# A vision tower's tokeniser: one float32r matmul a tile in place of two bfloat16 ones, patches in four streamed row blocks, segment sums every fifth group

## The chip, the cores and the metric

The kernel runs on one core of a Trainium2 chip. The metric is the time of one execution on the device in microseconds (us); a group of runs is told by its median.

## The reference

128 images of 3 x 128 x 128 are processed. For each pixel a 3x3 convolution gives 196 logits, whose largest one is the pixel's segment; each segment's pixels are pooled by a softmax of a score, and the 196 pooled colours of an image become 196 tokens. They go through a causal linear attention and a mixture of 8 experts. Only the first part is touched by the change.

```
logits = conv(img, conv_w) + conv_b          # 3x3 taps, 3 planes -> 196 channels
labels = argmax(logits, axis=1)              # one of 196 for each pixel
masks  = labels == arange(196)
score  = sum_c masked[c] * score_w[c];  attn = softmax(score) over the pixels
pooled = sum over the pixels of masked * attn
h = (pooled @ embed_w + embed_b) * present
h = h + attention(layernorm(h));  h = h + experts(layernorm(h))
```

## The kernel before

**A round and its groups.** The program is unrolled: 128 rounds, one an image, and four more for what trails. A round has 65 groups, numbered k: 63 of two tiles, then two of one tile. A tile is 128 pixels on the partitions by 196 logits. In a round the image's pixels are labelled while the tokens of the four images before it go through attention and experts, one stage a round. Which piece of that work stands behind which group is set by three tables, `PE_AT`, `ACT_AT` and `DVE_AT`, one for each engine; nothing else orders them but the semaphores.

**The ring of five.** For group k, TensorE (PE) makes the logits in one of five PSUM banks (`pe_logits`); VectorE (DVE) takes the negated maximum of each pixel (`dve_group`, L410); ScalarE (ACT) turns the logits into a one-hot row by an exponential whose argument is 0 at the maximum and hugely negative elsewhere (`act_group`, L458), except for the seven groups of `BY_DVE`, which DVE does (L414). PE makes the logits of group k + 5 only when the one-hot rows of group k are out of the bank. So behind group k, PE's order is: logits of k + 5, then any sums, then what `PE_AT` puts at k.

**The logits.** The products need more than bfloat16's bits. The image is split into three bfloat16 parts and the weights into three; twelve planes (nine parts and three repeated) by nine taps fill 108 rows of the contraction, two rows of ones carry the bias. Two matmuls a tile, with weights `wA` (L329) and `wB` (L330), add up to the logits. The patch tile is the stationary operand: for each of them 128 columns of patches are loaded, here a column of the image, with a stride of one padded row.

**The patches.** GpSimd (POOL) splits the image (`pool_split`, L270 to L273), SyncE (SP) writes the planes padded to DRAM and reads them back nine times shifted (`sp_patches`, L224: 36 transfers an image, each of 12 rows of 8,320 bytes), into one of two whole-image buffers.

**The sums.** Every 13 groups (`BATCH`), PE adds the last 26 tiles to the segment sums (`pe_sums`, L341): the features of the pixels (32 columns, `fs`) are stationary and the one-hot rows moving, in turn on four strips of 32 columns of the array. Each tile's pixels must have their features on the same partitions. The one-hot ring `RING` has 26 places.

**Other names.** L968 are the experts' matmuls, eight groups a round (`PE_AT["experts"]`), read by DVE two times each (`dve_mix`, L986 and L984); L802/L803 the attention's scores, L818 to L820 its sums, L926 the router, L860/L861/L850 output and gate. L358 (`pe_top`) spreads the score maxima. `pool_z` is the token's normalisation, `pool_features` makes `fs`.

## Time and profile before

| what | value |
|---|---|
| median of 3 runs | 6833.38 us (6831.39 to 6838.25) |
| the profiled execution's own time | 6843.14 us |
| its span, first to last instruction | 6841.3 us |
| PE, DVE, ACT, POOL busy | 93%, 87%, 80%, 43% |
| moved by DMA | 569.35 MB, 83 GB/s |
| granted clock of TensorE, mean | 0.995 |

The profile is of one execution. "PE" is its matmuls, whose ends are modelled and which overlap, so that 93% busy is more than the engine's real load; "PEld" are its weight loads, whose starts show the real cadence. The whole program is 128 nearly equal rounds, so one round in the middle stands for all; the one shown begins at 2124.48 us, with the maxima of group 0, and the next begins at 2176.76 us.

### The profile page before, as it was taken

The page shows a single profiled execution, that of the slowest core. Times are in us where ns is not written, and L with a number is a line of the kernel's source. Part 1 is how long each engine was busy: PE and PEld are TensorE (multiplying, and loading weights), DVE is VectorE, ACT ScalarE, POOL GpSimd, SP SyncE. Part 2 cuts the span into 40 slices and gives each one's busy share as a digit, 9 for nine tenths or more (in the row PEclk, how much of TensorE's full clock was granted, in tenths as well). Part 3 has the DMA queues.
Part 4 walks back from the last instruction along what each step waited for, and adds up shares of the span by engine and source line. Part 5 has one row for each costly group of instructions (what it writes and reads, how often), then busy time and mean ns, then how long its engine had stood idle before and what let it go on. Part 6 is the DMA issues. An engine that isn't in the chain of part 4 may idle for free.

```text
span 6841.3 us, 173249 instructions
## 1 busy us (share of the span) xinstructions
PE 6373.3 (93%) x62762; PEld 5056.7 (74%) x62762; DVE 5923.9 (87%) x14883; ACT 5451.6 (80%) x16385; POOL 2923.2 (43%) x5791
## 2 busy tenths in 40 slices
PE   5999999999999999999999999999999999999997
PEld 4777777777777777777777777777777777777774
DVE  6888888888888888888888888888888888888884
ACT  5888888888888888888888888888888888888883
POOL 4444444444444444444444444444444444444441
PEclk9999999999999999999999999999999999999998
DMA  3333333333333333333333333333333333333330
GB/s 98 92 79 86 89 83 81 88 88 80 84 89 85 81 86 88 83 81 89 89 79 84 89 85 81 86 89 81 82 89 88 79 85 88 85 81 87 89 79 6
DMA packets 394353, 569.35 MB, mean 83 GB/s; under 512 B 261027, under 2 KB 338202, under 8 KB 338203
## 3 DMA queue, kind: packets, MB, share of 16 engines
q1 hardware_dynamic: 393499, 558.28, 31.5%
q8 instruction: 498, 8.16, 0.5%
q14 instruction: 356, 2.92, 0.1%
HBM read 487.62 MB, written 70.40 MB: 82 GB/s over the span
## 4 chain that ended last, share of the span: by engine, by line
PE 59%; ACT 29%; DVE 8%; issue 3%; SPq 0%; POOL 0%; DMA 0%; DVEq 0%; POOLq 0%
ACT onehot L458 26%; PE psum L968 18%; PE psum L329 13%; PE psum L330 10%; PE psum L341 8%; PE psum L802 4%; DVE negmx L410 2%; ACT expx L784 2%; DVE mixa L986 1%; PE psum L819 1%; PE psum L820 1%; PE psum L803 1%; DVE onehot L414 1%; DVE qk L789 1%; PE psum L818 1%
## 5 line engine op out<-in xcount | busy, mean ns | idle before, releaser
L458 ACT ACTIVATE onehot<-psum,negmx 128x196 bf16<-128x196 f32 x14592 | 5058.0, 470 | 977.5 <-DVE negmx L410 963.4
L410 DVE TENSOR_REDUCE negmx<-psum 128x2 f32<-128x392 f32 (+1 forms) x8320 | 4280.9, 554 | 201.8 <-PE psum L330 157.9
L329 PE MATMUL psum<-wA,patches 128*128 128x196 bf16 x16384 | 3373.1, 260 | 355.3 <-ACT onehot L458 247.2
L329 PEld LDWEIGHTS psum<-wA,patches 128*128 128x128 bf16 x16384 | 2494.1, 152 | 949.8 <-ACT onehot L458 636.5
L330 PE MATMUL psum<-wB,patches 128*128 128x196 bf16 x16384 | 3172.3, 248 | 0.0
L330 PEld LDWEIGHTS psum<-wB,patches 128*128 128x128 bf16 x16384 | 2568.9, 157 | 171.7 <-issue 170.3
L968 PE MATMUL psum<-wff,xT 128*98 128x384 f32 x4096 | 1540.0, 499 | 18.9 <-DVE mixb L986 12.9
L993 POOL TENSOR_TENSOR outb<-mixa,mixb 98x192 f32<-98x192 f32 x256 | 151.6, 592 | 2220.2 <-DVE mixb L986 1491.5
L968 PEld LDWEIGHTS psum<-wff,xT 128*98 128x98 f32 x4096 | 598.8, 166 | 388.5 <-issue 330.0
L341 PE MATMUL psum<-onehot,fs 128*32 128x196 bf16 x16384 | 630.4, 283 | 0.4 <-ACT onehot L458 0.3
L341 PEld LDWEIGHTS psum<-onehot,fs 128*32 128x32 bf16 x16384 | 517.5, 207 | 69.5 <-ACT onehot L458 0.9
L283 POOL TENSOR_TENSOR feat<-xin,feat 128x384 f32<-128x384 f32 x128 | 127.8, 999 | 996.3 <-ACT feat L449 996.2
L986 DVE SCALAR_TENSOR_TENSOR mixa<-psum,wt,mixa 98x192 f32<-98x192 f32 x768 | 318.1, 414 | 267.4 <-PE psum L968 267.1
L414 DVE SCALAR_TENSOR_TENSOR onehot<-psum,negmx 128x392 bf16<-128x392 f32 x896 | 497.2, 555 | 0.0
L807 ACT COPY aT<-psum 98x294 f32<-98x294 f32 x512 | 210.2, 410 | 229.0 <-PE psum L803 228.6
L813 POOL TENSOR_TENSOR aT<-aT,tri 98x196 f32<-98x196 f32 x512 | 287.6, 572 | 203.7 <-ACT aT L807 203.5
L986 DVE SCALAR_TENSOR_TENSOR mixb<-psum,wt,mixb 98x192 f32<-98x192 f32 x768 | 316.5, 412 | 4.5
L802 PE MATMUL psum<-qk 64*98 64x196 f32 x1024 | 288.7, 362 | 9.7 <-DVE h L876 1.8
L784 ACT ACTIVATE expx<-psum,minus 128x392 f32<-128x392 f32 x256 | 160.7, 628 | 67.2 <-PE psum L778 67.2
L986 DVE SCALAR_TENSOR_TENSOR mixa<-psum,wt,h 98x192 f32<-98x192 f32 x256 | 105.8, 413 | 86.0 <-PE psum L968 86.0
L802 PEld LDWEIGHTS psum<-qk 64*98 64x98 f32 x1024 | 125.2, 159 | 71.4 <-issue 31.0
L803 PE MATMUL psum<-qk 64*98 64x98 f32 x1024 | 169.6, 246 | 0.0
(165 smaller groups left out, 5989.3 us busy)
## 6 DMA issues: line engine op xcount, KB each, us to landing
patches<-planes_pad SPq DMA_DIRECT2D x4608, 97.5 KB
planes_pad<-xs SPq DMA_DIRECT2D x128, 292.5 KB, 5.1
xin<-in_x SPq DMA_DIRECT2D x128, 192.0 KB, 2.8
out<-outb SPq DMA_DIRECT2D x128, 147.0 KB
planes_pad<-xs SPq DMA_DIRECT2D x128, 97.5 KB, 5.5
wff<-in_expert_wT SPq DMA_DIRECT2D x2, 576.0 KB
wqk<-in_Wq SPq DMA_DIRECT2D x1, 192.0 KB
wqk<-in_Wk SPq DMA_DIRECT2D x1, 192.0 KB
```

What stands on the lines that cost most here:

```text
L329: pe.matmul(out, tap_rows[par][:, :, w], wA[:, :], start=True, stop=False, skip_group_check=True)
L330: mm = pe.matmul(out, tap_rows[par][:, :, w], wB[:, :], start=False, stop=True, skip_group_check=True)
L341: mm = pe.matmul(acc[32 * q:32 * q + 32, 0:S], fs[:, par, :, w], onehot[:, ring(b, k), t], start=(w < 4), stop=(w >= W - 4), skip_group_ch ...
L410: dve.tensor_reduce(negmx[:, ring(b, k), 0:m], src, AX.X, ALU.max, negate=True).then_inc(max_ready, 1)
L414: dve.scalar_tensor_tensor(out=onehot[:, ring(b, k - 1), 0:m], in0=logits[(k - 1) % SLOTS][:, 0:m * S].rearrange("p (t s) -> p t s", t=m), ...
L458: hot = act.activation(onehot[:, ring(b, k), t], logits[k % SLOTS][:, t * S:(t + 1) * S], ACT.Exp, bias=negmx[:, ring(b, k), t:t + 1])
L784: act.activation(expx[:, hp], G[:, 0:2 * S], ACT.Exp, bias=minus1[:, 0:1]).then_inc(sm["er_ready"], 1)
L802: pe.matmul(G[0:SC, 0:S], k[:, 0:SC], q, start=True, stop=True)
L803: pe.matmul(G[0:SC, S:S + SC], k[:, SC:S], q[:, SC:S], start=True, stop=True).then_inc(sm["at_done"], 1)
L813: pool.tensor_tensor(v, v, tri[0:SC].unsqueeze(1).to_broadcast([SC, 2, SC]), ALU.mult).then_inc(sm["masked"], 1)
L968: mm = pe.matmul(F[0:SC, 0:2 * DIM], rows_of(xT, par, kc, c), wff[:, kc, 2 * DIM * pair:2 * DIM * (pair + 1)], start=(kc == 0), stop=(kc = ...
L986: ins = dve.scalar_tensor_tensor(out=mix[:, par, c], in0=y, scalar=w, in1=(mix if pair else h1)[:, par, c], op0=ALU.mult, op1=ALU.add)
```

## The change

The image and the weights are now split in two float32r parts. Six planes, repeated once, by nine taps again fill 108 rows, and a single weight tile `wK` holds the high part of the weights for the first six planes and the low part for the others; one matmul a tile (L339) makes the logits. Patches now have four bytes an element; four blocks of 32 image rows share one buffer of the size of the two before, and block s of the next image is fetched when the logits of block s of this image are made. A tile is now a row of the image, so scores and features are needed transposed: PE transposes the three planes (`pe_xt`, L368) and ACT copies them out (`act_xt_in`). POOL's split has two operations instead of four, and the score's three wait for the transposed image. Sums come every 5 groups, and the ring has 13 places. The tables move several pieces later.

```
-PIECES = 4
+BLOCKS = 4
+BH = H // BLOCKS
+PARTS = 6
-RING = 26
+RING = 13
-BATCH = 13
+BATCH = 5
-PE_AT = dict(t2=0, t3=2, total=7, t1=7, top=11, router=18, qk=(12, 16), out=(24, 30), h=32, scores=(35, 39, 42, 45),
-             sums=(53, 54, 55, 56), experts=(20, 25, 31, 36, 41, 46, 51, 56), prep=(12, 22, 34))
...
+PE_AT = dict(t2=0, t3=2, xt=4, t1=6, total=8, qk=(12, 16), top=17, router=21, out=(24, 30), h=32, scores=(35, 39, 42, 45),
+             sums=(53, 54, 55, 56), experts=(24, 29, 34, 38, 43, 48, 53, 58), prep=(12, 23, 34))
...
-    patches = sb("patches", [P, 2, H * PW], BF16)
+    patches = sb("patches", [P, BLOCKS, BH * PW], F32R)
...
+    xt = sb("xt", [P, 2, C, H], F32)
+    xs = sb("xs", [P, 2, PARTS, PW], F32R)
...
+    def sp_planes(sp, b):
+        n, par = b // 2, b % 2
+        sp.wait_ge(split_done, b + 1)
+        for s in range(BLOCKS):
+            need(sp, patches_in[s], (b - 1) * (16 * TAPS))
+        sp.dma_start(pad_v[par][:, 0:PARTS, :], xs[:, par].bitcast(F32)).then_inc(planes_out[par], 16)
+        sp.dma_start(pad_v[par][:, PARTS:PLANES, :], xs[:, par].bitcast(F32)).then_inc(planes_out[par], 16)
         sp.wait_ge(planes_out[par], n * 32 + 32)
...
+    def sp_block(sp, b, s):
+        par = b % 2
+        if b:
+            last = NG if s == BLOCKS - 1 else (s + 1) * BH // 2
+            sp.wait_ge(logits_ready, (b - 1) * NG + last)
         for j in range(TAPS):
...
+            off = (j // 3 + s * BH) * PW + j % 3
+            sp.dma_start(patches[j:TAPS * PLANES:TAPS, s].bitcast(F32), pad_d[par, :, off:off + BH * PW]).then_inc(patches_in[s], 16)
...
+        need(pool, planes_out[par], n * 32)
+        step(pool.tensor_tensor(high, X, zeros(C), ALU.add))
+        pool.tensor_tensor(low, X, high, ALU.subtract).then_inc(split_done, 1)
+
+    def pool_score(pool, n, par):
+
+        b = 2 * n + par
+        step = Steps(pool, pool_steps, b * POOL_STEPS + 1)
+        pool.wait_ge(xt_copied, b + 1)
...
-            pe.matmul(out, tap_rows[par][:, :, w], wA[:, :], start=True, stop=False, skip_group_check=True)
-            mm = pe.matmul(out, tap_rows[par][:, :, w], wB[:, :], start=False, stop=True, skip_group_check=True)
+            h = STARTS[k] + t
+            s, row = h // BH, h % BH * PW
+            if row == 0:
+                pe.wait_ge(patches_in[s], (b + 1) * (16 * TAPS))
+            mm = pe.matmul(logits[k % SLOTS][:, t * S:(t + 1) * S], patches[:, s, row:row + W], wK[:, :],
+                           start=True, stop=True, skip_group_check=True)
...
+    def pe_xt(pe, b, par):
+
+        pe.wait_ge(x_in[par], (b // 2) * 16 + 16)
+        for c in range(C):
+            mm = pe.transpose(tot[:, P + c * H:P + (c + 1) * H], xin[:, par, c], identf[:, :])
+        mm.then_inc(xt_made, 1)
...
+    def act_xt_in(act, b, par):
+        act.wait_ge(xt_made, b + 1)
+        need(act, feats_ready, b - 1)
+        act.copy(xt[:, par].rearrange("p c h -> p (c h)"), tot[:, P:P + C * H]).then_inc(xt_copied, 1)
...
+            for s in range(1, BLOCKS):
+                if more:
+                    g["sp_block"](sp, b + 1, s)
```

The order of PE, second half of a steady round, before: from a group of experts (L968) to the next scores (L802). Each tile is a pair L329, L330; the 26 sums are one row.

```order
L968 MATMUL psum<-wff,xT 98x384 x2
L329 MATMUL psum<-wA,patches 128x196
L330 MATMUL psum<-wB,patches 128x196
...
L341 MATMUL psum<-onehot,fs 32x196 x26
L329 MATMUL psum<-wA,patches 128x196
L330 MATMUL psum<-wB,patches 128x196
L329 MATMUL psum<-wA,patches 128x196
L330 MATMUL psum<-wB,patches 128x196
L802 MATMUL psum<-qk 98x196
L803 MATMUL psum<-qk 98x98
```

The same place of the changed kernel (L985 are the experts, L819/L820 the scores, L351 the sums).

```order
L985 MATMUL psum<-wff,xT 98x384 x2
L339 MATMUL psum<-wK,patches 128x196 x2
L351 MATMUL psum<-onehot,fs 32x196 x10
L339 MATMUL psum<-wK,patches 128x196 x2
L819 MATMUL psum<-qk 98x196
L820 MATMUL psum<-qk 98x98
```

A tile has gone from two matmuls to one, and the sums stand in ten where there were 26, about two and a half times as often.

ACT, first half of a steady round, before: copies for the experts (L914), for the attention (L771), its exponentials (L784), the router's (L943) and the features' (L449), between the one-hot rows (L458).

```order
L914 COPY xT<-psum 96x392
L458 ACTIVATE onehot<-psum,negmx 128x196 x12
L771 CAST cTb<-psum 128x196
L458 ACTIVATE onehot<-psum,negmx 128x196 x4
L784 ACTIVATE expx<-psum,minus 128x392
L458 ACTIVATE onehot<-psum,negmx 128x196 x10
L784 ACTIVATE expx<-psum,minus 128x392
L458 ACTIVATE onehot<-psum,negmx 128x196 x8
L943 ACTIVATE re<-rd 98x20
L458 ACTIVATE onehot<-psum,negmx 128x196 x6
L449 ACTIVATE feat<-score,negm 128x128
```

The same place of the changed kernel.

```order
L931 COPY xT<-psum 96x392
L475 ACTIVATE onehot<-psum,negmx 128x196 x4
L467 COPY xt<-psum 128x384
L475 ACTIVATE onehot<-psum,negmx 128x196 x6
L788 CAST cTb<-psum 128x196
L475 ACTIVATE onehot<-psum,negmx 128x196 x6
L801 ACTIVATE expx<-psum,minus 128x392
L475 ACTIVATE onehot<-psum,negmx 128x196 x10
L801 ACTIVATE expx<-psum,minus 128x392
L475 ACTIVATE onehot<-psum,negmx 128x196 x16
L883 ACTIVATE th<-psum 98x192
L960 ACTIVATE re<-rd 98x20
```

ACT has one copy more (L467), two groups behind the copy of xT, and the router's exponential stands four groups later.

## Rows read from the trace of the kernel before

**Rows 1.** The page: busy shares, granted clock, chain by engine.
```profile
PE 6373.3 (93%) x62762; PEld 5056.7 (74%) x62762; DVE 5923.9 (87%) x14883; ACT 5451.6 (80%) x16385; POOL 2923.2 (43%) x5791
...
PE 59%; ACT 29%; DVE 8%; issue 3%; SPq 0%; POOL 0%; DMA 0%; DVEq 0%; POOLq 0%
```

**Rows 2.** Windows of one round: busy of PE, PEld, DVE, ACT, POOL; clock; DMA share; GB/s.
```profile
2124.48:2176.76 52.28, 49.39 (x490) 39.40 (x490) 45.86 (x118) 42.40 (x129) 22.75 (x46) 1.00 0.33 85
2124.48:2146.54 22.06, 19.73 (x225) 16.08 (x225) 19.17 (x53) 19.85 (x62) 11.73 (x32) 1.00 0.34 77
2146.54:2176.76 30.22, 29.67 (x275) 23.32 (x267) 26.69 (x67) 22.55 (x69) 11.01 (x15) 1.00 0.33 91
```

**Rows 3.** ACT, timeline of the first stretch: start, length, what, idle before it.
```profile
2129.23 3.87 ACT L458 ACTIVATE onehot<-psum,negmx 128x196 bf16<-128x196 f32 x12
...
2135.63 0.59 ACT L784 ACTIVATE expx<-psum,minus 128x392 f32<-128x392 f32 x1 [0.58 <-PE psum L778]
...
2144.51 1.49 ACT L458 ACTIVATE onehot<-psum,negmx 128x196 bf16<-128x196 f32 x4 [1.40 <-DVE negmx L410]
2145.75 0.56 ACT L449 ACTIVATE feat<-score,negm 128x128 f32<-128x128 f32 x1
```

**Rows 4.** DVE, timeline: the router's wait, and the end of the round.
```profile
2142.51 0.17 DVE L951 TENSOR_REDUCE rsum<-re 98x2 f32<-98x16 f32 x1 [1.00 <-ACT re L943]
...
2167.42 1.98 DVE L410 TENSOR_REDUCE negmx<-psum 128x2 f32<-128x392 f32 x4
2170.14 0.42 DVE L986 SCALAR_TENSOR_TENSOR mixa<-psum,wt,mixa 98x192 f32<-98x192 f32 x1 [0.74 <-PE psum L968]
```

**Rows 5.** The chain of waits from 2146 to 2156 us, by line.
```profile
by line: PE psum L968 37.9%; PE psum L329 17.0%; PE psum L330 11.7%; PE psum L341 8.9%; issue 5.7%; DVE onehot L414 5.7%; PE psum L802 5.4%; DVE mixa L986 3.7%; PE psum L861 3.3%; PE psum L803 1.7%; PE psum L850 1.6%; PE psum L860 0.8%
```

**Rows 6.** PE's weight loads, timeline of 2156 to 2162.4 us.
```profile
2156.89 0.15 PEld L330 LDWEIGHTS psum<-wB,patches 128*128 128x128 bf16 x1
2157.15 0.82 PEld L341 LDWEIGHTS psum<-onehot,fs 128*32 128x32 bf16 x26
2158.07 0.15 PEld L329 LDWEIGHTS psum<-wA,patches 128*128 128x128 bf16 x1
...
2159.73 0.15 PEld L329 LDWEIGHTS psum<-wA,patches 128*128 128x128 bf16 x1
2159.81 0.15 PEld L330 LDWEIGHTS psum<-wB,patches 128*128 128x128 bf16 x1
2159.90 0.25 PEld L968 LDWEIGHTS psum<-wff,xT 128*98 128x98 f32 x2
...
2161.27 0.15 PEld L330 LDWEIGHTS psum<-wB,patches 128*128 128x128 bf16 x1 [0.17 <-issue]
...
2161.44 0.15 PEld L330 LDWEIGHTS psum<-wB,patches 128*128 128x128 bf16 x1
...
2162.37 0.15 PEld L329 LDWEIGHTS psum<-wA,patches 128*128 128x128 bf16 x1
```

**Rows 7.** PE's weight loads: float32 of 128 and of 98 columns.
```profile
2133.48 0.30 PEld L358 LDWEIGHTS psum<-identf,pmax 128*128 128x128 f32 x2
2133.71 0.15 PEld L329 LDWEIGHTS psum<-wA,patches 128*128 128x128 bf16 x1
...
3027.18 0.77 PEld L926 LDWEIGHTS psum<-wrt,xT 128*98 128x98 f32 x8
3027.82 0.18 PEld L329 LDWEIGHTS psum<-wA,patches 128*128 128x128 bf16 x1
```

**Rows 8.** SP's issues of one round, and the page's DMA queue.
```profile
2136.79 28.30 SPq L224 DMA_DIRECT2D patches<-planes_pad  x36
...
q1 hardware_dynamic: 393499, 558.28, 31.5%
```

**Rows 9.** The start: SP's first patches, PE's first logits.
```profile
18.91 26.81 SPq L224 DMA_DIRECT2D patches<-planes_pad  x36
...
47.99 0.36 PE L329 MATMUL psum<-wA,patches 128*128 128x196 bf16 x1 [25.91 <-DMA patches<-planes_pad]
```

More of the change, by code:

```diff
@@ L14 @@
 BF16 = mybir.dt.bfloat16
+F32R = mybir.dt.float32r
 P = 128
@@ L26 @@
 LOGIT_SCALE = 2.0 ** 64
-ONES_PAIR = float(np.array([0x3F803F80], np.uint32).view(np.float32)[0])
 NF = 13
@@ L183, in segment_sums @@
     planes_out = [sem(f"planes_out{p}") for p in range(2)]
-    patches_in = [sem(f"patches_in{p}") for p in range(2)]
+    patches_in = [sem(f"patches_in{s}") for s in range(BLOCKS)]
+    xt_made = sem("xt_made")
+    xt_copied = sem("xt_copied")
     pool_steps = sem("pool_steps")
@@ L246, in sp_start @@
         sp.wait_ge(borders_out, 96)
-        sp.wait_ge(ones_even, 1)
-        sp_patches(sp, 0, 0)
-    POOL_STEPS = 9
+        sp.wait_ge(ones_dve, 2)
+        sp.wait_ge(ones_pool, 2)
+        sp_planes(sp, 0)
+        for s in range(BLOCKS):
+            sp_block(sp, 0, s)
+    POOL_STEPS = 7
     def zeros(m):
@@ L302, in pool_ones @@
     def pool_ones(pool):
-        pool.wait_ge(split_done, 1)
-        pool.memset(patches[96:P, 1].bitcast(F32), ONES_PAIR).then_inc(ones_odd, 1)
-        pool.wait_ge(ones_odd, 1)
+        for s in (2, 3):
+            pool.memset(patches[96:P, s].bitcast(F32), 1.0).then_inc(ones_pool, 1)
+        pool.wait_ge(ones_pool, 2)
     LAG = SLOTS
-    tap_rows = [patches[:, p].rearrange("q (h w) -> q h w", w=PW) for p in range(2)]
     def wait_hot(pe, b, k):
@@ L1045, in pool_round @@
                 g["pool_split"](pool, *image(i, par, 1))
+                g["pool_score"](pool, *image(i, par, 1))
             if r == 1:
@@ L1075, in pe_round @@
                     t["pe_t3"](pe, b - 4)
+                if more and k == PE_AT["xt"]:
+                    need(pe, t["mixed"], 16 * (b - 4))
+                    need(pe, g["negm_ready"], b + 1)
+                    need(pe, g["tot_copied"], 2 * (b - 1))
+                    g["pe_xt"](pe, b + 1, 1 - par)
                 if does[1] and k == PE_AT["total"]:
                     need(pe, t["mixed"], 16 * (b - 4))
+                    pe.wait_ge(g["xt_copied"], min(b + 2, B))
                     g["pe_total"](pe, b - 1, 1 - par)
@@ L1105, in act_round @@
                     g["act_group"](act, b, k)
+                if more and k == ACT_AT["xt_in"]:
+                    g["act_xt_in"](act, b + 1, 1 - par)
                 if more and k == ACT_AT["e"]:
```

117 lines of the change are left out of this document (47 added, 70 removed).

## The prediction

> **What bounds the kernel now.** The page gives PE 93%, DVE 87% and ACT 80% busy, and a chain of 59% PE and 29% ACT [rows 1]. Neither engine alone is the bound, so I read one round in two stretches: from the maxima of group 0 to those of group 29, and from there to the next round. The windows show 22.06 us and 30.22 us of a round of 52.28 us, at the full clock [rows 2]. The reader should compare the columns within a row.
>
> In the first stretch no engine is full: ACT is busy 19.85 us of 22.06, DVE 19.17 [rows 2]. ACT's own line shows where the rest goes: twelve one-hot rows in 3.87 us without a gap (0.32 each), then 0.58 us until PE brings the attention's product and 1.40 us until a maximum comes [rows 3]. That maximum was late since DVE had stood 1.00 us before L951, for the router's exponential, which lies behind ACT's backlog [rows 4]. So this stretch is bound by ACT, with a stall of about 2 us that two engines make for each other.
>
> In the second stretch PE is busy 29.67 of 30.22 us, DVE 26.69, ACT 22.55 [rows 2], and the chain there is nearly all PE: L968 37.9%, the two logits' lines 28.7%, the sums 8.9% [rows 5]; DVE waits 0.74 us for experts at L986 [rows 4]. But PE's busy time is overlapped, so I count its real load by the cadence of the weight loads [rows 6]:
> - a logits' matmul 0.084 us (2159.73, 2159.81, 2159.90), a tile 0.168; the stretch has 70 tiles, 11.8 us;
> - experts: from 2159.90 to 2161.27 less one logits' matmul, 1.29 us; seven groups of the eight lie in the stretch, 9.0 us;
> - scores: from 2161.44 to 2162.37 less 0.08, 0.85 us; four, 3.4 us;
> - a batch of 26 sums: from 2156.89 to 2158.07 less 0.08, 1.10 us, of which the 26 loads take 0.82; two batches, 2.2 us;
> - the attention's sums, four groups of six float32 matmuls at 0.085 (below), 2.0 us; output, gate and h about 0.6 us.
>
> The sum is 29.0 of 30.22 us: PE bounds this stretch, and 1.2 us is left over in waits for slots.
>
> **What a tile costs after.** The trace has no float32r matmul. Its cost is the larger of two times, if weight loads stay hidden behind matmuls as they do now. The load: two float32 loads of 128 columns go from 2133.48 to 2133.71, 0.11 us each; eight of 98 columns from 3027.18 to 3027.82, 0.08 each [rows 7]. The time goes with the columns, 0.85 ns each, and float32r patches have 128. The stream of 196 columns: 0.084 us if it goes at bfloat16's pace, which the bfloat16 rows bound from below. From above: a float32 matmul of 384 columns (experts) is two instructions of 1.29/4 = 0.32 us each, so 196 columns would take 0.164 us in one such instruction, and 0.33 us in both. I take 0.110 us, the load's pace, because the changed program has one instruction a tile and the nearest row for its load is float32 of the same 128 columns. The ends are 0.084 and 0.33.
>
> The Trainium skill speaks against part of the change here: "TensorE: Matmul & The Clock Gate", section on weight-path performance modes, says that the fast weight load is used for 128 weights of a dtype that is not FP32. Its formula there, columns by 1.2 GHz, makes 107 ns an estimate for the load, and the 0.11 us of the float32 rows agrees. By that rule the single matmul saves about 0.06 us a tile rather than 0.084. The skill's "FP8 and Floating Point Precision", TensorE Precision Notes, says that true FP32 is four passes, while the reduced kind reads four bytes and truncates; that would make the stream one pass, and no run here has shown it yet.
>
> **PE in the second stretch, after.** 70 tiles at 0.110 are 7.7 us. A batch of ten sums costs 10 x 0.82/26 = 0.32 us and the same 0.28 us of switching in and out (1.10 - 0.82), 0.60 us; seven batches fall here, 4.2 us, where 2.2 stood: the smaller batches cost 2.0 us. Experts, scores, sums, output stay (15.0 us). Sum 26.9 us, against DVE's 26.69 us of busy time, which the change leaves alone [rows 2]; the two are level. ACT has 22.55 plus the features' exponentials that move in (0.56 us [rows 3] and a small one). With the 1.2 us of leftover waits I take 28.1 us, 2.1 less than 30.22. If a tile costs 0.084, PE has 25.1, DVE is the bound, and 0.2 us more is gained.
>
> **The first stretch, after.** PE has slack here: 58 tiles save 3.4 us at 0.110, the sums cost 1.5 more, three transposes 3 x 0.11. None of it is waited for much. ACT gets L467, a copy of 128x384; I price it at 0.4 us, below the 0.56 us of the exponential with its 128 columns on the path [rows 3] and above one one-hot row's 0.32. The features leave (0.6 us). The router's chain keeps its distance on all three engines (PE 21, DVE 26, ACT 27, DVE 28, before 18, 22, 23, 24), with DVE now five groups behind PE where it was four; its wait of 1.00 us stays, but L789 no longer stands directly behind it on DVE, so ACT starves less: 0.5 us. The product waited for 0.58 us stood behind 26 sums and now stands behind ten: 0.3 us. In sum 22.06 + 0.4 - 0.6 - 0.5 - 0.3 = 21.1, say 21.3 us.
>
> **New waits and their cover.** PE's `pe_xt` waits for an image loaded a round earlier; behind it in its queue are the logits of group 10 on. ACT's copy waits for it three groups later; the one-hot rows behind it would stop if it were late, and then PE's slots. POOL's score waits for that copy; behind it stand `pool_z` and the features, needed by PE at group 6 and group 4 of the next round, tens of us on. SP waits for the logits of each block. A patch transfer's issue takes 28.30/36 = 0.79 us [rows 8] and its twelve rows double in bytes. The queue moved 558 MB in 31.5% of 16 engines' span [rows 8], that is 16 GB/s an engine; twelve rows of 16,640 bytes on twelve engines take 1.03 us each, a block 9.3 us, a round 37 us of 49. Block 3 is asked for at group 60 and needed at group 43 of the next round, over 30 us later; block 0 is asked for at group 11 and needed at group 60. So I cost the doubled traffic at nothing; without that cover a late block would cost up to 9 us a round.
>
> **The start.** The first logits wait at 47.99 us for all 36 transfers, issued in 26.81 us [rows 9]. Now nine of them are enough: 27 x 0.74 = 20 us less, of which longer fills on POOL ahead of the split take back some 5: 15 us.
>
> **The sum.** A round goes from 52.28 to 49.4 us, 2.9 less; some 123 rounds run in this state: 354 us; with the start 369. From the profiled execution's 6843 us that makes 6474; the median of the runs lies 10 us below it: 6465 us.
>
> **The rivals.**
> - **Slower: the float32r stream goes at float32's pace.** For it: the only four-byte streams of the trace run at 0.32 us for 384 columns an instruction [rows 6]. At 0.164 a tile (two cycles a column), PE has 11.5 + 4.2 + 15.0 + 1.2 = 31.9 us in the second stretch, 1.7 more than now; less the start, 6833 + 209 - 15 = about 7030. It decides from 0.14 us a tile on: 70 x 0.14 + 20.4 = 30.2. Chance 0.11. At 0.33 a tile, all four passes, PE alone carries its 46 us of now plus 128 x 0.16 = 20.7 and 2.6 for the sums and transposes, 69 us a round: about 8900. Against both: one instruction a tile. Chance 0.09.
> - **The gain turns into waits between DVE and ACT.** Both work through the same five slots, and the tables still set waits such as L951's and the experts'. If half of the 2.9 us is lost that way or to a tile of 0.125 us: 6833 - 180 = 6650. For it: PE and DVE become level in the second stretch. Chance 0.15, a fifth of it near no change.
> - **The stalls of the first stretch vanish as well.** ACT's waits of 1.98 us there [rows 3] came of PE's and DVE's queues; without them, and with DVE full in the second stretch, a round is 19.8 + 26.9 = 46.7 to 48 us: about 6300. Against: the router's chain stays. Chance 0.08.
> - **Forecast as worked out**, 6380 to 6580: chance 0.57.
>
> **The numbers.** The range from 6280 to 6790 holds the forecast, the richer gain and the lost half; the slow streams, 0.20 together, are left out. Its ends are a round of 48 us below and nearly no gain above. A change of 0.2%, 14 us, is about what this measurement can tell: faster 0.77, within 0.03, slower 0.20.
>
> **What would show it.** L339's weight loads follow each other at 0.11 us where PE runs free, with the load and not the stream as the pace. The second stretch takes about 28 us, with DVE at 95% of it and waits of DVE for L985 shorter; the first about 21, with ACT as the fullest engine and the wait for the router's `re` still there (L968 in the changed code). Ten sums take 0.6 us. No wait ends with a patch transfer after the first. A cadence of 0.16 or more, or a new wait on `xt`, would prove it wrong.

## The result and the profile after

The changed kernel takes 6765.72 us (median of 4 runs, 6762.97 to 6773.03), the kernel before 6832.39 us beside it: a ratio of 0.990, with a 95% interval from 0.989 to 0.992. Faster, as forecast, but by 67 us and not by 368, and inside the range only near its upper end. The profiled execution took 6773.03 us with a span of 6771.3 us and a mean granted clock of 0.939, where it was 0.995 before.

The page after (busy us of each engine; then the granted clock in 40 slices, the queue of the DMAs, and the chain by engine), against [rows 1, 8]:
```profile
PE 6277.2 (93%) x46762; PEld 4717.3 (70%) x46762; DVE 5938.4 (88%) x14880; ACT 5481.6 (81%) x16513; POOL 2712.6 (40%) x5536
...
PEclk9799999999999999999999999999999999999999
...
q1 hardware_dynamic: 393499, 1069.47, 50.1%
...
PE 54%; ACT 30%; DVE 13%; issue 2%; SPq 1%; POOL 0%; DMA 0%; DVEq 0%; POOLq 0%
```
PE issues 16,000 instructions fewer and is hardly less busy: its busy time holds waits between overlapped instructions, as before. What grew is DVE's part of the chain (section 4 of the page: the work that ended last, followed back), 8% to 13%.

One round by windows, in the columns of [rows 2] (length, then busy PE, PEld, DVE, ACT, POOL; clock; DMA share; GB/s), cut as there at the maxima of group 29. The last two rows are the end of the first stretch, where the clock falls:
```profile
1922.78:1973.99 51.21, 47.87 (x366) 35.57 (x365) 46.12 (x117) 42.71 (x129) 21.05 (x44) 0.97 0.52 164
1922.78:1943.94 21.16, 18.91 (x148) 14.00 (x148) 18.23 (x50) 20.39 (x63) 9.80 (x29) 0.93 0.63 188
1943.94:1973.99 30.05, 28.96 (x219) 21.57 (x217) 27.90 (x68) 22.32 (x66) 11.25 (x15) 1.00 0.45 148
1937.19:1940.60 3.41, 2.93 (x29) 2.36 (x28) 3.26 (x11) 3.41 (x13) 0.71 (x4) 1.00 0.58 178
1940.60:1944.02 3.42, 3.42 (x18) 2.10 (x18) 1.40 (x10) 2.72 (x10) 0.00 (x0) 0.52 0.71 224
```
The first stretch went from 22.06 to 21.16 us, and ACT is busy 20.39 of it: it has no slack left. The second went from 30.22 to only 30.05 us, although PE has 56 matmuls fewer in it (219 for 275). There DVE is busy 27.90 us, where it was 26.69. Averaged over rounds 5 to 126 (rounds are counted from 0, by DVE's rows of the maxima), the stretches are 21.44 and 30.06 us after, 22.05 and 30.18 before: 0.73 us a round, 89 us in all. The later start takes 30 back and the end of the program gives 10. Below, "on the mean" is this average in the run named.

PE's weight loads after (start, length, what, idle before), over the same place:
```profile
1942.93 0.29 PEld L985 LDWEIGHTS psum<-wff,xT 128*98 128x98 f32 x1 [0.35 <-issue]
1944.20 1.42 PEld L339 LDWEIGHTS psum<-wK,patches 128*128 128x128 f32 x10 [0.34 <-issue]
...
1950.01 0.17 PEld L867 LDWEIGHTS psum<-mb,cTb 128*98 128x98 bf16 x2 [1.26 <-DVE gated L887]
1950.13 0.53 PEld L339 LDWEIGHTS psum<-wK,patches 128*128 128x128 f32 x4
1950.76 0.40 PEld L351 LDWEIGHTS psum<-onehot,fs 128*32 128x32 bf16 x10
1951.26 0.25 PEld L985 LDWEIGHTS psum<-wff,xT 128*98 128x98 f32 x2
1951.67 0.17 PEld L985 LDWEIGHTS psum<-wff,xT 128*98 128x98 f32 x1 [0.16 <-issue]
1951.99 0.17 PEld L985 LDWEIGHTS psum<-wff,xT 128*98 128x98 f32 x1 [0.16 <-issue]
```
Where PE runs free, loads of L339 follow at about 0.11 us a tile. The ten sums of L351 go from 1950.76 to 1951.26, with the logits before and after, 0.5 to 0.6 us. But a little ahead PE stands 1.26 us for `gated`, with slots to fill behind it: a wait that is not in the trace of before.

The waits by line (us in total, times, longest), first of the kernel before:
```profile
DVE mixa L986 <- PE psum L968: 353.1, 525, 3.0
DVE rsum L951 <- ACT re L943: 125.4, 128, 1.0
DVE e4s L678 <- DMA wff<-in_expert_b: 5.1, 1, 5.1
```
and of the changed kernel:
```profile
DVE rsum L968 <- ACT re L960: 234.6, 128, 2.2
DVE mixa L1003 <- PE psum L985: 224.4, 474, 3.0
PE psum L867 <- DVE gated L887: 131.9, 128, 1.1
DVE e4s L695 <- DMA wff<-in_expert_b: 29.7, 1, 29.7
```
The wait for experts shrank by 1.0 us a round. The router's grew by 0.85, and 1.0 us of PE for `gated` is new.

### The profile page after: what moved, and what is told of

It reads as the page before. It is cut to its first block, busy times and chain, and to the rows that moved or that the text cites. A ratio compares the mean times of both kernels' runs of the same rounds, so it can differ in the third digit from the quotient of the medians.

```text
span 6771.3 us, 142514 instructions
## 1 busy us (share of the span) xinstructions
PE 6277.2 (93%) x46762; PEld 4717.3 (70%) x46762; DVE 5938.4 (88%) x14880; ACT 5481.6 (81%) x16513; POOL 2712.6 (40%) x5536
## 4 chain that ended last, share of the span: by engine, by line
PE 54%; ACT 30%; DVE 13%; issue 2%; SPq 1%; POOL 0%; DMA 0%; DVEq 0%; POOLq 0%
ACT onehot L475 25%; PE psum L985 18%; PE psum L339 17%; DVE negmx L425 7%; PE psum L351 6%; PE psum L819 4%; ACT expx L801 2%; PE psum L837 1%; PE psum L836 1%; PE psum L820 1%; DVE mixb L1003 1%; PE psum L835 1%; DVE mixa L1003 1%; PE psum L878 1%; DVE onehot L429 1%
## 5 line engine op out<-in xcount | busy, mean ns | idle before, releaser
L339 PE MATMUL psum<-wK,patches 128*128 128x196 f32 x16384 | 3545.4, 329 | 314.5 <-ACT onehot L475 266.1
L339 PEld LDWEIGHTS psum<-wK,patches 128*128 128x128 f32 x16384 | 2511.0, 203 | 1084.1 <-ACT onehot L475 658.3
L985 PE MATMUL psum<-wff,xT 128*98 128x384 f32 x4096 | 1623.3, 521 | 15.7 <-DVE mixb L1003 8.0
L351 PE MATMUL psum<-onehot,fs 128*32 128x196 bf16 x16384 | 963.7, 313 | 0.9 <-ACT onehot L475 0.9
L985 PEld LDWEIGHTS psum<-wff,xT 128*98 128x98 f32 x4096 | 651.0, 176 | 430.6 <-issue 360.9
L351 PEld LDWEIGHTS psum<-onehot,fs 128*32 128x32 bf16 x16384 | 630.1, 204 | 211.2 <-issue 63.3
L293 POOL TENSOR_TENSOR feat<-xt,feat 128x384 f32<-128x384 f32 x128 | 140.5, 1098 | 1041.8 <-ACT feat L461 1041.7
L1003 DVE SCALAR_TENSOR_TENSOR mixa<-psum,wt,mixa 98x192 f32<-98x192 f32 x768 | 349.5, 455 | 155.5 <-PE psum L985 155.0
L281 POOL TENSOR_TENSOR term<-xt,scw 128x384 f32<-128x384 f32 x128 | 106.0, 828 | 572.6 <-ACT xt L467 572.6
L1003 DVE SCALAR_TENSOR_TENSOR mixb<-psum,wt,mixb 98x192 f32<-98x192 f32 x768 | 313.2, 408 | 0.0
L819 PE MATMUL psum<-qk 64*98 64x196 f32 x1024 | 294.7, 368 | 1.2 <-ACT aT L824 1.2
L968 DVE TENSOR_REDUCE rsum<-re 98x2 f32<-98x16 f32 x128 | 21.8, 170 | 234.6 <-ACT re L960 234.6
L1003 DVE SCALAR_TENSOR_TENSOR mixa<-psum,wt,h 98x192 f32<-98x192 f32 x256 | 131.1, 512 | 69.5 <-PE psum L985 69.5
L298 POOL TENSOR_TENSOR fs<-fres,fs 128x512 bf16<-128x512 f32 x128 | 171.1, 1337 | 10.0
L820 PE MATMUL psum<-qk 64*98 64x98 f32 x1024 | 170.8, 247 | 0.0
```

Source lines behind the costliest of these rows:

```text
L339: mm = pe.matmul(logits[k % SLOTS][:, t * S:(t + 1) * S], patches[:, s, row:row + W], wK[:, :], start=True, stop=True, skip_group_check=True)
L351: mm = pe.matmul(acc[32 * q:32 * q + 32, 0:S], fs[:, par, :, w], onehot[:, ring(b, k), t], start=(w < 4), stop=(w >= W - 4), skip_group_ch ...
L819: pe.matmul(G[0:SC, 0:S], k[:, 0:SC], q, start=True, stop=True)
L820: pe.matmul(G[0:SC, S:S + SC], k[:, SC:S], q[:, SC:S], start=True, stop=True).then_inc(sm["at_done"], 1)
L985: mm = pe.matmul(F[0:SC, 0:2 * DIM], rows_of(xT, par, kc, c), wff[:, kc, 2 * DIM * pair:2 * DIM * (pair + 1)], start=(kc == 0), stop=(kc = ...
L1003: ins = dve.scalar_tensor_tensor(out=mix[:, par, c], in0=y, scalar=w, in1=(mix if pair else h1)[:, par, c], op0=ALU.mult, op1=ALU.add)
```

## The experiments

Each ratio is to the kernel before, run on the same chip. My theory after the result: the single matmul gave PE its time back, and what came with it (the table positions that the transposed image needs, ACT's copy) put ACT in the first and DVE in the second stretch at or near their limit. Rivals: the lower clock, the doubled patch traffic, single waits, the start.

### Is it the clock, or the traffic?

**e2.** The logits' matmuls of groups 12 to 31 are issued twice, so that PE's stream does not thin out:
```
+            for _ in range(2 if 12 <= k <= 31 else 1):
                 mm = pe.matmul(logits[k % SLOTS][:, t * S:(t + 1) * S], ...
```


> The changed kernel, with each logits' matmul of groups 12 to 31 issued twice (the second writes the same values again), so that TensorE streams more where it has slack. Clock theory: the granted clock rises from 0.94 to 0.99 or more and a round loses about 0.9 us (the slope of rounds over their low-clock time is 0.15 us a us): about 6660. Queue theory: the clock may rise, but the time stays at 6750 to 6780, since the waits are set by the order and VectorE. If the extra 40 x 0.11 = 4.4 us of TensorE's time matters, it is slower, about 6900.

Measured: 6746.74 us, ratio 0.987 (0.985 to 0.988), mean clock 0.984 from 0.939. The clock came back and only 19 us with it. The 40 extra loads a round are 4.4 us of PE's time. On the mean the first stretch, where they lie, did not grow (21.53 us), but they may hide a part of the clock's price: 19 us is the gain net of them, and the price of the clock alone was not measured.

**e3.** Patch transfers after the second image carry a quarter of their bytes (three quarters of the patches are left as they were, so the logits are others):
```
-            sp.dma_start(patches[j:TAPS * PLANES:TAPS, s].bitcast(F32), pad_d[par, :, off:off + BH * PW])
+            n = BH * PW // (4 if b > 1 else 1)
+            sp.dma_start(patches[j:TAPS * PLANES:TAPS, s, 0:n].bitcast(F32), pad_d[par, :, off:off + n])
```


> The changed kernel with each patch transfer after the second image cut to a quarter of its length; the rest of the patches is stale, so this leaves out three quarters of the patch traffic (and computes other logits). Traffic theory: VectorE's and PSUM's work is lengthened by the doubled transfers (mixa 455 ns against 414, busy time of the second stretch 27.9 against 26.7 us), and 0.5 us or more a round comes back: below 6700. Rival: the traffic is hidden, 6755 to 6775.

Measured: 6756.27 us, ratio 0.989 (0.988 to 0.991). 9 us from three quarters of the traffic, within the spread of these runs (6747.9 to 6780.0). The traffic is no cause of weight, and DVE's busy time in the second stretch stayed at 27.9 us, so the transfers do not lengthen it either.

### Are single waits the cause?

**e1.** ACT does the router's exponential one group earlier:
```
-ACT_AT = dict(... router=27, ...
+ACT_AT = dict(... router=26, ...
```


> The changed kernel, with the router's exponential on ScalarE one group earlier (26 for 27), so that it stands ahead of the attention's tanh. Queue theory: VectorE's 1.87 us wait a round for it is so long because it lies behind a tanh that waits for a TensorE product; it falls to about 1.0, and a round loses 0.6 to 0.9 us: about 6670 us. Clock theory (the half clock, some 5.7 us a round, is what keeps the gain back): little changes in the clock, at most 0.2 us a round, about 6745.

Measured: 6740.46 us, ratio 0.987 (0.985 to 0.988). Its waits and windows:
```profile
DVE mixa L1003 <- PE psum L985: 380.7, 524, 3.0
PE psum L867 <- DVE gated L887: 136.0, 128, 1.1
DVE rsum L968 <- ACT re L960: 79.5, 124, 0.9
...
2213.90:2233.82 19.92, 17.68 (x146) 13.47 (x146) 18.22 (x50) 19.54 (x61) 9.85 (x29) 0.95 0.65 196
2233.82:2265.07 31.25, 30.13 (x221) 22.12 (x219) 27.93 (x69) 23.02 (x69) 11.05 (x15) 0.98 0.43 144
```
The router's wait fell by 155 us and the one for experts rose by 156. The first stretch lost 1.2 us and the second won it: DVE arrives earlier at the first mix, which PE has not ready. 25 us is left of it.

**e4.** PE's `h` two groups later, so that `gated` is there:
```
-PE_AT = dict(... out=(24, 30), h=32, ...
+PE_AT = dict(... out=(24, 30), h=34, ...
```

> The changed kernel, with TensorE's matmuls for h (L867) at group 34 instead of 32. Queue theory: TensorE now stands 1.0 to 1.2 us a round before L867 for a product that VectorE makes at group 35, with the logits of the next groups behind it; two groups later the wait falls below 0.4 us and a round loses 0.5 to 1 us: about 6680. Rival: VectorE is the bound there and has its slots full, nothing changes: 6755 to 6775.

Measured: 6784.33 us, ratio 0.993 (0.991 to 0.995), 19 us slower than the changed kernel. PE's wait of 131.9 us is gone, and DVE has one for the same thing from the other side:
```profile
DVE h L893 <- PE psum L867: 90.7, 128, 1.3
PE psum L867 <- DVE gated L887: 2.4, 3, 0.8
```
Here too the wait did not go when one end of it was moved; it changed sides.

### What is each part worth?

**e8.** The changed kernel with the first logits' matmul of every group issued twice, three loads for two tiles: 0.165 us a tile, the pace of before.
```
+            for _ in range(2 if t == 0 else 1):
                 mm = pe.matmul(...
```


> The changed kernel, with the first logits' matmul of every group issued twice: TensorE's logits load rises from 0.110 to 0.165 us a tile, that of the kernel before. It measures what the single matmul itself is worth. My forecast's step (TensorE bounds the second stretch by its load): 3.85 us more there, of which some 2.5 us a round are felt: about 7060. Two-bounds theory: TensorE has slack of 2 us or so in the second stretch once VectorE bounds it, so 1 to 2 us a round: 6890 to 7010. If TensorE's load does not matter any more: under 6800.

Measured: 7066.88 us, ratio 1.034 (1.033 to 1.036). So at PE's old load the rest of the change makes the kernel 234 us slower, and the single matmul gives 301 us back.
```profile
4923.96:4956.50 32.54, 31.53 (x250) 24.79 (x249) 28.50 (x69) 22.46 (x66) 11.40 (x15) 1.00 0.39 132
```
All of it lies in the second stretch (32.54 us for 30.05; on the mean 32.97 for 30.06, and the first not longer). What came out is what had been expected by the forecast's own step, about 7060, and not the 6890 to 7010 of the theory that DVE bounds this stretch. The two can be joined: by the forecast's prices PE's load is 26.9 + 3.85 = 30.8 us here, above DVE's, so PE bounds this run, whatever bounds the changed kernel.

**e9.** The other side: the kernel before with the small batches alone:
```
-BATCH = 13
+BATCH = 5
```

> The kernel before, with BATCH = 5 and nothing else: ten sums every fifth group. My forecast's price: eight more switches of 0.28 us a round, 2.2 us, of which 1.4 in the second stretch, where TensorE is the bound: 1.4 to 2 us a round, about 7010 to 7090 us. The changed kernel with TensorE's old load (7067) suggests the same: the rest of the change costs 1.8 us a round. Rival (the rest comes from the tables, the transposes and the copy on ScalarE): under 6870.

Measured: 6744.88 us, ratio 0.987 (0.986 to 0.989). The batches that I had priced as a loss gain 88 us by themselves:
```profile
1784.52:1805.36 20.84, 19.95 (x211) 16.16 (x210) 18.75 (x52) 19.24 (x62) 11.56 (x32) 1.00 0.32 76
1805.36:1836.06 30.70, 30.70 (x282) 24.04 (x281) 27.26 (x67) 22.91 (x69) 11.20 (x15) 1.00 0.33 93
```
The second stretch is 0.5 us longer than in [rows 2], with PE busy without a gap; the first is 1.2 us shorter. My reading, which no run tests by itself, is that nothing that ACT needs stands behind 26 sums on PE any more. DVE's busy time in the second stretch is 0.57 us more (27.26 for 26.69) with the same operations in it; why was not found.

**e12.** The kernel before with `BATCH = 5` and all the new table positions, but bfloat16 pairs, no transposes and no copy:
```
-PE_AT = dict(... router=18, ... experts=(20, 25, 31, 36, 41, 46, 51, 56), ...
+PE_AT = dict(... router=21, ... experts=(24, 29, 34, 38, 43, 48, 53, 58), ...
-DVE_AT = dict(... router1=22, ... mix=(26, 27, 30, 31, 36, 37, ...
+DVE_AT = dict(... router1=26, ... mix=(29, 30, 33, 34, 39, 40, ...
```

> The kernel before, with BATCH = 5 and all positions of the changed kernel's tables, but none of its float32r, transposes or row blocks. Tables theory: the later router and experts push two of the 16 mixes and the drain of ScalarE's backlog into the wrong stretch, and cost what the single matmul gives, 1.5 to 2.5 us a round: 6930 to 7060, near the changed kernel with TensorE's old load (7067). Rival: the tables cost little (under 0.5 us a round, 6745 to 6800), and the rest lies with ScalarE's extra copy, the transposes and the clock.

Measured: 6892.73 us, ratio 1.009 (1.008 to 1.010), 148 us slower than e9:
```profile
1607.70:1628.12 20.42, 19.95 (x211) 16.25 (x210) 18.22 (x50) 19.94 (x62) 11.63 (x31) 1.00 0.31 71
1628.12:1660.46 32.34, 31.39 (x285) 24.31 (x284) 28.19 (x68) 22.48 (x66) 11.36 (x15) 1.00 0.33 92
```
Against e9, DVE has 0.53 us less in the first stretch and 0.93 us more in the second. That is the table: before, two mixes stood at groups 26 and 27; now the first two stand at 29 and 30, and a mix takes 0.41 to 0.53 us. The second stretch grew by 1.6 us and the first lost 0.4. The run moves all the new positions at once, so that 148 us is their price together; how much of the 1.6 us is due to the two mixes, and how much to the later router and experts, is not separated. It also brings a wait of PE for `gated`, 79.3 us in all where the kernel before had 0.2, and lengthens the router's wait from 112.2 (e9) to 177.7 us, without any float32r. The changed kernel took this step too.

**e18.** e12 with a copy of 128x384 on ACT behind group 7, from a tile that is always there, to price the copy without the transposes:
```
+                if does[2] and k == 7:
+                    if r == 2:
+                        act.wait_ge(t["mats_ready"], 7)
+                    act.copy(t["spare"][:, par], t["mall"][:, 0:384])
```


> The kernel with the old matmuls, BATCH = 5 and the new tables (6893), with a copy of 128x384 added on ScalarE behind group 7 of each round from the third on, from a constant tile into a spare one. Theory: ScalarE is the bound of the first stretch (19.9 us busy, 0.2 idle), so its 0.4 us come out whole: 6893 + 50, about 6940, a third of the 174 us between this kernel and the changed one at the same TensorE load. Rival: hidden, 6885 to 6905.

Measured: 6940.36 us, ratio 1.016 (1.015 to 1.018): 48 us for the copy. (The stand-in takes 0.53 us each, the changed kernel's own L467 0.48, so this is if anything a little too much.) The first stretch went from 20.42 to 20.76 us, and ACT's busy time in it by the same 0.33:
```profile
4328.80:4349.56 20.76, 20.04 (x210) 16.26 (x209) 18.21 (x50) 20.27 (x63) 11.58 (x31) 1.00 0.31 78
```

**e10.** The changed kernel with batches of eight groups:
```
-BATCH = 5
+BATCH = 8
```

> The changed kernel, with BATCH = 8: nine batches of 16 sums a round for thirteen of ten. Four switches less, 1.1 us of TensorE a round. Batch theory: TensorE's bursts still reach VectorE in the second stretch, 0.3 to 0.7 us a round, about 6700. Rival (VectorE bounds the second stretch): within 15 us of 6766.

Measured: 6789.23 us, ratio 0.993 (0.992 to 0.994), 24 us slower than with 5; neither expectation had that sign.
```profile
2248.14:2278.13 29.99, 27.19 (x205) 20.26 (x204) 28.18 (x68) 22.52 (x66) 11.53 (x15) 1.00 0.41 138
```
PE is busy 1.8 us less in the second stretch than in the changed kernel, and the stretch is as long as it was (on the mean 29.97 us for 30.06). So PE's load no longer bounds it. The first stretch grew, to 21.71 on the mean.

### If ACT bounds the first stretch, relieve it there

Seven of the one-hot groups are made by DVE. **e5** makes group 20 one of them instead of group 50, the same number in a round:
```
-BY_DVE = (5, 12, 30, 42, 47, 49, 50)
+BY_DVE = (5, 12, 20, 30, 42, 47, 49)
```


> The changed kernel, with one of the one-hot groups that VectorE makes moved from the second stretch (50) to the first (20). Two-bounds theory (ScalarE bounds the first stretch with 20.5 us busy of 21.4, VectorE the second with 27.9 of 30.1): the first loses up to 0.6 us, the second up to 0.47; about 0.6 us a round, 6690 us. Rival (the waits in the order set both stretches, and no engine's load): within 15 us of the changed kernel's 6766.

Measured: 6604.77 us, ratio 0.967 (0.965 to 0.969).
```profile
2527.52:2547.62 20.10, 18.18 (x154) 13.94 (x154) 18.39 (x51) 19.60 (x61) 9.83 (x29) 1.00 0.66 198
2547.62:2577.26 29.64, 27.76 (x215) 20.77 (x214) 27.67 (x68) 22.86 (x68) 11.21 (x15) 1.00 0.45 149
```
161 us, over twice the gain of the whole change, from one number, and 85 us better than expected. On the mean of the rounds the first stretch lost 1.06 us, for 0.8 us of ACT's work, and the second 0.34: ACT had been the bound of the first, as its 20.39 of 21.16 us said.

**e6.** Two more of them in the first stretch than before:
```
-BY_DVE = (5, 12, 30, 42, 47, 49, 50)
+BY_DVE = (5, 10, 16, 22, 30, 42, 47)
```

> As before, two groups moved: VectorE makes 5, 10, 16, 22 in the first stretch and 30, 42, 47 in the second. Two-bounds theory: ScalarE's load in the first falls by 1.2 us to 19.3, level with VectorE's 19.2, and VectorE's in the second to 27.0: about 1.0 us a round less, 6640 us. Rival: 6750 to 6780, or slower, where ScalarE gets late in the second stretch.

Measured: 6581.31 us, ratio 0.963 (0.962 to 0.965). 23 us more than e5. DVE and ACT are level in the first stretch then (18.95 and 19.28 us, in e13's rows below, with the same tuple).

**e11.** e5's tuple in the kernel before.

> The kernel before, with VectorE's one-hot group 50 moved to 20. If the balance of ScalarE and VectorE is worth 1.25 us a round whatever TensorE does, about 6690. Two-bounds theory: TensorE bounds the second stretch here, so only the first can gain, 0.3 to 0.6 us a round: 6760 to 6800.

Measured: 6758.26 us, ratio 0.989 (0.988 to 0.990). Relief of 74 us there, so the first stretch leant on ACT already; the change made it lean twice as much.

**e17.** The kernel before with e6's tuple and `BATCH = 5`.

> The kernel before with BATCH = 5 and VectorE's one-hot groups at 5, 10, 16, 22, 30, 42, 47: the best that two edits of tables make of the old matmuls. If TensorE's load is what the single matmul takes away once the rest is in balance, this kernel stays bound by TensorE in the second stretch (30.7 us) and gains only in the first: 6680 to 6740, 2 to 3% above the changed kernel with the same balance (6559). Rival: the single matmul is worth nothing net, 6560 to 6620.

Measured: 6669.81 us, ratio 0.977 (0.976 to 0.979).
```profile
4108.00:4128.29 20.29, 19.76 (x211) 16.11 (x210) 19.70 (x54) 18.36 (x58) 11.51 (x32) 1.00 0.31 77
4128.29:4158.98 30.69, 30.69 (x283) 24.07 (x281) 26.32 (x65) 24.00 (x73) 11.23 (x15) 1.00 0.33 93
```
PE is busy 30.69 of 30.69 us: the bfloat16 pair bounds the second stretch, as in e9, and with the same tuple the changed kernel is 88 us faster (6581.31).

### The start, and the best version

**e7.** The weights are loaded behind the first patch block and not behind all four:
```
-        for s in range(BLOCKS):
-            sp_block(sp, 0, s)
+        sp_block(sp, 0, 0)
... (behind the loads of the weights)
+            for s in range(1, BLOCKS):
+                g["sp_block"](sp, 0, s)
```


> The changed kernel, with the layer's weights loaded after the first block of patches and ahead of the other three. Start theory: VectorE stands 29.7 us in the first round for weights that are queued behind 36 patch transfers, and round 5 begins 30 us later than before; with the weights 20 us earlier, 15 to 25 us come back: about 6745. Rival: blocks 1 to 3 are now late by the weights' 10 us and more, and nothing or 10 us the other way.

Measured: 6749.53 us, ratio 0.988 (0.986 to 0.990), 16 us faster. The wait of 29.67 us for weights is 4.59, and round 5, by DVE's rows of the maxima, begins at 301 instead of 327 us (296 before the change).

**e13.** e6 and e7 together.

> The changed kernel, with VectorE's one-hot groups at 5, 10, 16, 22, 30, 42, 47 and the weights loaded behind the first block of patches. The two gains are in different places and should add: 6581 less 16 to 25, about 6560.

Measured: 6558.56 us (6550.76 to 6565.44), ratio 0.960 (0.959 to 0.961), the fastest of all. Its rounds take 49.95 us on the mean.
```profile
4805.20:4825.31 20.11, 18.10 (x157) 14.03 (x156) 18.95 (x53) 19.28 (x59) 9.87 (x29) 1.00 0.62 182
4825.31:4854.93 29.62, 27.42 (x212) 20.46 (x211) 27.20 (x66) 23.46 (x70) 11.29 (x15) 1.00 0.48 160
```

**e14.** e13 with the router's whole chain some eight groups earlier (PE 13, DVE 17 and 20, ACT 18), to remove its wait and not only move it:
```
-PE_AT = dict(... top=17, router=21, ...
+PE_AT = dict(... top=18, router=13, ...
-ACT_AT = dict(... router=27, ...
+ACT_AT = dict(... router=18, ...
-DVE_AT = dict(... negm=21, router1=26, router2=28, ...
+DVE_AT = dict(... negm=22, router1=17, router2=20, ...
```

> The same, with the router ahead of the score's top row: TensorE at group 13, VectorE at 17 and 20, ScalarE at 18, the top row at 18 and negm at 22. Theory: VectorE's wait of 0.77 us a round for the router's exponential (1.87 in the changed kernel) is a wait for ScalarE's backlog, and goes when two groups lie between question and answer, while the first experts are not waited for longer: 0.4 to 0.8 us a round, 6460 to 6510. Rival (as with the router alone one group earlier, the wait goes on to the first experts): within 25 us of the kernel with the two edits.

Measured: 6757.73 us, ratio 0.989 (0.988 to 0.990), 199 us slower than e13:
```profile
DVE mixa L1002 <- PE psum L984: 522.1, 686, 3.8
...
2422.48:2441.94 19.46, 16.38 (x144) 12.75 (x144) 18.90 (x52) 18.08 (x55) 10.04 (x29) 0.99 0.62 181
2441.94:2474.11 32.17, 31.08 (x224) 22.78 (x222) 27.27 (x67) 25.00 (x76) 11.04 (x15) 0.96 0.45 152
```
The first stretch gained 0.65 us and the second lost 2.5: DVE comes to the first mix sooner and waits there for PE: its waits for experts are 522.1 us, 234.5 in e13.

**e15.** e14's idea with experts and mixes back where they stood before the change, mixes 26 and 27 in the first stretch again:
```
-PE_AT = dict(... router=13, ... experts=(24, 29, 34, 38, 43, 48, 53, 58), ...
+PE_AT = dict(... router=12, ... experts=(21, 25, 31, 36, 41, 46, 51, 56), ...
-DVE_AT = dict(... router1=17, router2=20, ... mix=(29, 30, 33, 34, ...
+DVE_AT = dict(... router1=15, router2=18, ... mix=(26, 27, 30, 31, ...
```

> The changed kernel with the balanced one-hot groups, the early weights, the router early (TensorE 12, VectorE 15 and 18, ScalarE 16, top row 16, negm 19) and experts and mixes back at the old positions (21, 25, 31 ... and 26, 27, 30 ...). Theory: the early router alone (6758) lost its gain because the first experts then stood late, at group 24 behind L878 and often at half clock (VectorE waits 3.0 us at group 29); with the experts three groups earlier that wait goes, and with it both prices of the tables: a round of 49 us or less, 6400 to 6500. Rival: the wait moves on to the next expert, 6540 to 6600.

Measured: 6767.29 us, ratio 0.990 (0.989 to 0.992), at a mean clock of 0.910. Not better; both expectations failed.
```profile
2569.77:2591.92 22.15, 19.23 (x148) 14.68 (x148) 19.56 (x54) 18.96 (x57) 9.52 (x29) 0.85 0.65 201
2591.92:2621.15 29.23, 28.72 (x220) 21.64 (x218) 25.84 (x64) 23.85 (x74) 11.51 (x15) 1.00 0.40 135
```
DVE has 2.1 us less in the second stretch than in the changed kernel, and the stretch is only 0.8 us shorter (0.5 on the mean); in the first no engine is full, and it is longer. So what bounds a stretch is not the load of one engine alone; here waits take up what the load of DVE gives.

**e16** doubles matmuls in e15, to hold the clock:
```
+            for _ in range(2 if 12 <= k <= 26 else 1):
                 mm = pe.matmul(...
```

> The same, with the logits' matmuls of groups 12 to 26 issued twice, which keeps TensorE streaming where it waits for ScalarE. Clock theory: the granted clock falls in the first stretch and then halves the pace of the first experts; with the clock kept up the kernel is 15 to 60 us faster than without. Rival: the 3 us more of TensorE's time a round cost as much as the clock gives: within 15 us.

Measured: 6766.05 us, ratio 0.990 (0.988 to 0.991), clock 0.959, and no gain net of 3.3 us more of PE's loads a round. That the clock's gain and the cost of these loads cancel, as the rival says, is not ruled out. Why the early router loses more than the wait that it removes stays open.

## Why the prediction was right and wrong

**The path of the 67 us.** The runs make a chain: before 6832; small batches (e9) 6745, 88 us less; the new table positions (e12) 6893, 148 more; copy, transposes and the rest of the new layout at PE's old load (e8) 7067, 174 more, of which the copy is 48 (e18); the single matmul 6766, 301 less. The order in which the parts are taken matters (e12 has bfloat16 pairs and e8 does not), so these are steps of one path and not prices that hold everywhere. Of the last 126 us the later start is some 20; the rest is 0.27 us a round in the first stretch and 0.61 in the second (e18 to e8, on the mean). The transposes, the clock (0.996 to 0.983) and the block transfers can have a part in it, and were not priced singly.

**Right.**
- A tile's load: 0.110 us forecast. In the rows above four loads take 0.53 us, which is three steps of 0.11 and the last load's own 0.19; through the whole trace 0.11 is the usual step. It is the pace of a float32 load of 128 columns [rows 7], so the float32r stream of 196 columns takes no longer than that. Both rivals of a slow stream are out. The Trainium skill, "TensorE: Matmul & The Clock Gate", section on weight-path performance modes, says that the fast weight load needs an input type other than FP32. The trace agrees with it: 0.110 us a load here, where the bfloat16 matmuls followed each other at 0.084.
- That the single matmul is worth hundreds of microseconds: from e8 to the changed kernel 65 loads of 0.11 us a round, 7.2 us of PE's time, are worth 301 us, some 2.4 us a round, all in the second stretch.
- No wait on patches after the first, and doubled traffic at nothing: e3 gave 9 us.
- Ten sums at 0.6 us; the copy at 0.4 us (e18: 0.33 us of the stretch).
- ACT as the fullest engine of the first stretch, the router's wait still there; 21.3 us forecast, 21.44 measured.

**Wrong, by its size: the second stretch at 28.1 us.** It is 30.06. Two terms made the forecast too short, and a third was wrong the other way. Of the 301 us between the gain that was forecast (368) and the measured one (67), this stretch is some 240 and the start 45.
- "DVE's 26.69 us of busy time, which the change leaves alone." It doesn't: the change's own table moves the mixes of groups 26 and 27 to 29 and 30, over the cut that I had made at group 29. DVE has 27.90 us there, 1.2 more. At 0.41 to 0.53 us each the two mixes are 0.8 to 0.9 us of it. The rest is operations that take longer (L1003's 0.46 us, L986's 0.41 before); in e9, which moves no mix, DVE already had 0.57 us more, and why was not found. e12 shows the tables' step without any float32r: DVE 27.26 to 28.19, the stretch 30.70 to 32.34 us. With DVE at 27.90, PE's 26.9 was not the larger sum, and e10 bears that out: less of PE's work left the stretch as it was. I had the table in front of me and did not move the mixes for DVE.
- "With the 1.2 us of leftover waits." DVE stands idle 2.15 us there, and PE waits for `gated` 1.0 us a round, which is new and came in large part with the tables (e12). e1 and e4 show that such a wait moves when one end is moved, and e15 that waits can take up what a lower load of DVE gives. That two engines which are both almost full, with five slots between them, wait longer for each other than one full engine does is my reading; no run varies the slots.
- "The smaller batches cost 2.0 us." Measured in e9: 0.5 us in this stretch, and 1.2 us gained in the first. As a cost in time the sign of this edit was wrong, though the price of ten sums as PE's load held. This error made the forecast too slow and not too fast. I had counted PE's load, and for what stands behind a batch only 0.3 us in the first stretch.

**Wrong in the first stretch, though its sum came out.** That 21.3 meets 21.44 is luck: the small batches alone took 1.2 us off it (e9) and the tables 0.4 (e12), where I had 0.3 and 0.5 us for fewer waits and 0.6 for the features; the copy and the rest of the layout gave 1.0 back, where I had 0.4. And I wrote that the router's wait "stays" at 1.00 us and that ACT starves less. The wait is 234.6/128 = 1.83 us on the mean, for a reason that the rows of ACT and DVE show:
```profile
1937.45 4.80 ACT L475 ACTIVATE onehot<-psum,negmx 128x196 bf16<-128x196 f32 x14
1942.54 0.33 ACT L883 ACTIVATE th<-psum 98x192 f32<-98x192 f32 x1 [0.29 <-PE psum L878]
1942.77 0.21 ACT L960 ACTIVATE re<-rd 98x20 f32<-98x20 f32 x1
```
```profile
1943.01 0.17 DVE L968 TENSOR_REDUCE rsum<-re 98x2 f32<-98x16 f32 x1 [1.92 <-ACT re L960]
```
Fourteen one-hot rows and the output's `th` stand ahead of `re` on ACT, and DVE waits at its end. ACT itself has only a gap of 0.29 us here, for PE's L878; e1, which puts `re` ahead of `th`, takes most of the wait away. So "ACT starves less" was true and the gain went into ACT's backlog: the stretch is bound by ACT's work, and 0.8 us of that moved to DVE gives 161 us (e5).

**Wrong: the start, 15 us less.** The first logits are indeed 15 us earlier: DVE's first maxima come at 34.14 us, and came at 48.88 before (PE's first matmul at 47.99 [rows 9]). But SP has one queue, and the weights of the other stages are behind the 36 transfers:
```profile
22.15 26.81 SPq L231 DMA_DIRECT2D patches<-planes_pad  x36
...
68.63 0.34 DVE L695 TENSOR_REDUCE e4s<-e 4x1 f32<-4x192 f32 x1 [29.67 <-DMA wff<-in_expert_b]
```
The wait stood in the trace of before too, with 5.1 us; with the logits no longer waiting, it took their place. Round 5 begins 30 us later than before, 45 off the forecast. e7 takes 25 of the 30 back, and 16 of the program's time.

**The rivals.** That the gain turns into waits between DVE and ACT had a chance of 0.15 and 6650 us; it comes nearest in kind (the router's wait did grow), but it had no term for work that crosses from one stretch to the other, and even it gave back only half; it gave a fifth of its 0.15 to "near no change". With ACT relieved and the start mended (e13) the round is 49.95 us, close to the 49.4 forecast, and the time 6559. That is no support for the forecast's sum: the first stretch is then 20.24 us on the mean, 1.1 below its term, and the second 29.71, 1.6 above.

## What to carry to other kernels

Sum every engine in every stretch from the new order of work, not only the engine that the change speeds up; a table that moves an operation by three groups can move it over a border between two bounds. Where engines are nearly full in a stretch and are coupled through a few slots, look in the windows for the one without slack (here ACT, 20.39 of 21.16 us) before any other is relieved, and do not expect a single wait to go when one end of it is moved. Before a small change of work is priced by its engine's time, look at what stands behind it in the queue.

## What the runs showed of the hardware

**The granted clock falls within the loop.** In nearly every round of the changed kernel, and mostly in the first stretch, where PE's work has gaps, the clock goes to half for some microseconds (0.52 in the last window row of the round above: 1.2 GHz instead of 2.4). The mean of 0.939 makes some 820 us at half clock in the whole program. In this round PE still works, and no gap between its weight loads in the rows before is over 0.4 us:
```profile
1940.37 0.30 PEld L339 LDWEIGHTS psum<-wK,patches 128*128 128x128 f32 x2 [0.33 <-ACT onehot L475]
...
1941.97 0.61 PEld L985 LDWEIGHTS psum<-wff,xT 128*98 128x98 f32 x2
1942.93 0.29 PEld L985 LDWEIGHTS psum<-wff,xT 128*98 128x98 f32 x1 [0.35 <-issue]
1943.58 0.29 PEld L985 LDWEIGHTS psum<-wff,xT 128*98 128x98 f32 x1 [0.35 <-issue]
```
Before the fall PE was busy 2.93 of 3.41 us, in it 3.42 of 3.42 (the last two window rows). From one load of an expert to the next it takes 0.65 us here (1942.93 to 1943.58) and 0.32 at the full clock (1951.67 to 1951.99 above). DVE waits for experts at such a place, but extra matmuls that lifted the clock gave only 19 us (e2) and nothing (e16), net of their own cost.

**A one-instruction float32r matmul** with 128 columns of patches and 196 of stream takes 0.110 us a tile, the pace of a float32 load of 128 columns; a bfloat16 one took 0.084, and a tile needed two.
